# The middle one of a tile's three output stores issued from ScalarE's queue instead of SyncE's, in a pairwise product kernel

## The chip, the cores and the metric

One core of one Trainium2 chip. The metric is the device time of one execution in microseconds, the median of several runs. The profile is that of one execution; its times are counted from the start of its span.

## What is computed

The input is 4096 rows of 32 fields with 64 numbers each, in fp32, and a 64 x 64 matrix W for each of the 496 pairs of fields i < j. For each row and each pair, field i is multiplied by the pair's matrix, and the result elementwise by field j:

```python
v_i = feature_emb[:, idx_i, :]
v_j = feature_emb[:, idx_j, :]
proj = jnp.einsum('bpe,pfe->bpf', v_i, W)
return proj * v_j
```

The output has 4096 x 496 x 64 fp32 numbers, 520 MB, and is by far the largest thing that moves. The input has 33.6 MB, W 8.1 MB.

## The kernel before, in words

The 4096 rows are cut into 32 tiles of 128. All of W is loaded once by SyncE's queue (SP), in six pieces, and stays in SBUF. A tile of x is loaded by ScalarE's queue (ACT, line 208) into one of two buffers `x_rows`; the load of tile t + 1 is issued at the start of tile t, once all units of tile t - 1 are done.

TensorE (PE) turns x in four turns a tile (line 235), transposing 3 or 5 chunks of 128 columns into a PSUM slot, and ACT copies each turn to `x_turned` (line 213). The turns stand before steps 2, 10, 14 and 18 of the tile's 20 steps (`TURN_BEFORE`). The fourth, before step 18, turns chunks of the next tile, so it waits for the next x (line 288).

A step has two units, a lower one on PE's first 64 rows (line 266) and an upper one on the other 64 (line 275). A unit writes up to 1024 columns into one of four PSUM slots. VectorE (DVE) takes the 40 units of a tile in order and multiplies each slot by the fields j from `x_rows` into `stage` (line 313), counting them in `unit_done`.

`stage` holds one whole tile of output, 124 KB on each partition, once. It is cut into three places: place 0 (fields 0 to 5, complete after unit 11), place 1 (fields 6 to 12, complete after unit 26) and place 2 (fields 13 to 30, complete after unit 39). Each place goes out with one store, of 5.60, 5.05 and 5.60 MB. In the next tile DVE must wait, before its first write of a place, until that place's store of the tile before has landed (line 310): at unit 0 for place 0, unit 12 for place 1, unit 25 for place 2. The first tile is cut into six stores.

SP waits for the last unit of each place and issues the store, in the order 0, 1, 2 (lines 184 to 188):

```python
PLACE_FIELDS = [range(0, 6), range(6, 13), range(13, 31)]
FIRST_TILE_FIELDS = [range(0, 4), range(4, 6), range(6, 9), range(9, 13), range(13, 18), range(18, 31)]
```

At the end SP waits for all stores (line 196). The functions that the change touches:

Of the kernel before, what the change touches and what calls it, by code (L numbers as in the profile page):

```python
# [10 lines left out]
P = 128  # L11
# [7 lines left out]
def pairs_of(i):  # L19
    return FIELDS - 1 - i  # L20


def first_pair(i):
    return i * (FIELDS - 1) - i * (i - 1) // 2
# [31 lines left out]
UNITS = 2 * N  # L56
# [11 lines left out]
TURNS = len(TURN_BEFORE)  # L68
# [21 lines left out]
PLACE_FIELDS = [range(0, 6), range(6, 13), range(13, 31)]  # L90
PLACES = len(PLACE_FIELDS)
PLACE_OF_FIELD = {i: q for q, f in enumerate(PLACE_FIELDS) for i in f}
FIRST_TILE_FIELDS = [range(0, 4), range(4, 6), range(6, 9), range(9, 13), range(13, 18), range(18, 31)]
# [3 lines left out]
def columns_of(fields):  # L97
    a = first_pair(fields[0]) * EMBED
    return slice(a, a + sum(pairs_of(i) for i in fields) * EMBED)


def last_unit_of(fields):

    return max(2 * s + h for s in range(N) for h in range(2) for p in STEPS[s][h] if p[0] in fields)


def stores_before(t, place):

    return 16 * (FIRST_TILE_STORES_AT[place] + t - 1)
# [19 lines left out]
def build(nc, x, wt, out):  # L129
    with ExitStack() as ctx:  # L130
        def sbuf(name, shape):
            return ctx.enter_context(nc.sbuf_tensor(name, shape, F32))

        def sem(name):
            return ctx.enter_context(nc.semaphore(name))
# [4 lines left out]
        stage = sbuf("stage", [P, COLS])  # L140
# [11 lines left out]
        unit_done = sem("unit_done")  # L152
        stored = [sem(f"stored{place}") for place in range(PLACES)]
# [3 lines left out]
        def over_tiles(tile):  # L157
            for t in range(TILES):
                tile(t, t % 2, t == 0, t == TILES - 1)
# [5 lines left out]
        def place_of_turn(n):  # L165
            return 2 * TURN_BEFORE[n] + n
# [5 lines left out]
        def slot_at(place):  # L172
            return slots[place % SLOTS]

        def turn_number(t, n):

            return t * TURNS + n + 2
# [4 lines left out]
        @block.sync  # L182
        def _(sp):
            def tile(t, buffer, first, last):
                for fields in FIRST_TILE_FIELDS if first else PLACE_FIELDS:
                    cols, place = columns_of(fields), PLACE_OF_FIELD[fields[0]]
                    sp.wait_ge(unit_done, t * UNITS + last_unit_of(fields) + 1)
                    sp.dma_start(out[bass.ds(t * P, P), cols], stage[:, cols]).then_inc(stored[place], 16)

            for n in range(len(W_LOADS)):  # L190
                cols = slice(W_END[n - 1] if n else 0, W_END[n])
                sp.dma_start(w[:, cols], wt[:, cols]).then_inc(w_landed[n], 16)
            over_tiles(tile)

            for place in range(PLACES):
                sp.wait_ge(stored[place], stores_before(TILES, place))
# [8 lines left out]
        @block.scalar  # L205
        def _(act):
            def load_x(t, buffer):
                act.dma_start(x_rows[:, buffer, :], x[bass.ds(t * P, P), :]).then_inc(x_landed[buffer], 16)

            def evacuate_turned(count, n, slot):  # L210
                act.wait_ge(part_turned, count)
                a, chunks = TURN_PLACE[n], len(TURN_CHUNKS[n])
                nc.scalar.activation(x_turned[:, a:a + chunks, :],  # L213
                                     slot[:, :chunks * P].rearrange("p (g b) -> p g b", b=P),
                                     COPY).then_inc(x_turned_ready, 1)

            def tile(t, buffer, first, last):
                if not last:
                    if not first:

                        act.wait_ge(unit_done, t * UNITS)
                    load_x(t + 1, 1 - buffer)
                for n in range(TURNS - last):
                    evacuate_turned(turn_number(t, n), n, slot_at(place_of_turn(n)))

            load_x(0, 0)
            evacuate_turned(1, TURNS - 1, FIRST_TURN_SLOT)
            over_tiles(tile)
# [113 lines left out]
```

## Time and profile before

| | |
|---|---|
| time, median of 3 runs | 1334.97 us (1334.63 to 1335.17) |
| time of the profiled execution | 1334.19 us |
| its span | 1332.4 us |
| granted clock of TensorE, mean | 0.977 |
| busy: PE, DVE, ACT | 94%, 89%, 6% |
| DMA | 562.59 MB, mean 422 GB/s |
| read from and written to memory | 41.68 MB, 520.09 MB |

The span goes from the first to the last instruction; the time is that of the whole execution and is somewhat longer. The busy share of PE is that of pipelined instructions with modelled ends. The DMA share of a stretch is the mean busy share of the core's 16 DMA engines; packets are booked in one piece, so that short stretches can show more than 1. The queue named q1 holds what SP issues, q10 what ACT issues. In the views, SPq and ACTq stand for the sequencers of SP and ACT that issue a DMA.

### The profile page before, as it was taken

The page shows a single profiled execution, that of the slowest core. Times are in us where ns is not written, and L with a number is a line of the kernel's source. Part 1 is how long each engine was busy: PE and PEld are TensorE (multiplying, and loading weights), DVE is VectorE, ACT ScalarE, POOL GpSimd, SP SyncE. Part 2 cuts the span into 40 slices and gives each one's busy share as a digit, 9 for nine tenths or more (in the row PEclk, how much of TensorE's full clock was granted, in tenths as well). Part 3 has the DMA queues.
Part 4 walks back from the last instruction along what each step waited for, and adds up shares of the span by engine and source line. Part 5 has one row for each costly group of instructions (what it writes and reads, how often), then busy time and mean ns, then how long its engine had stood idle before and what let it go on. Part 6 is the DMA issues. An engine that isn't in the chain of part 4 may idle for free.

```text
span 1332.4 us, 12814 instructions
## 1 busy us (share of the span) xinstructions
PE 1252.7 (94%) x5376; PEld 642.2 (48%) x5376; DVE 1182.0 (89%) x1504; ACT 77.6 (6%) x129; POOL 0.7 (0%) x6
## 2 busy tenths in 40 slices
PE   7999999999999999999999999999999999999992
PEld 3554544544545454445444454544455444554541
DVE  5999999988989989899898998989989899998992
ACT  0000000000000000000000000000000000000000
POOL 0000000000000000000000000000000000000000
PEclk9999999999999999999999999999999999999996
DMA  9999999999999999999999999999999999999997
GB/s 394 429 421 440 424 434 421 433 424 435 427 433 433 426 426 431 425 427 432 402 439 424 426 428 413 420 433 410 433 410 440 425 412 436 416 419 425 422 430 312
DMA packets 19786, 562.59 MB, mean 422 GB/s; under 512 B 2193, under 2 KB 2193, under 8 KB 2449
## 3 DMA queue, kind: packets, MB, share of 16 engines
q1 hardware_dynamic: 15120, 528.23, 92.5%
q10 hardware_dynamic: 4608, 33.56, 6.0%
q8 instruction: 42, 0.69, 0.2%
q14 instruction: 16, 0.12, 0.0%
HBM read 41.68 MB, written 520.09 MB: 422 GB/s over the span
## 4 chain that ended last, share of the span: by engine, by line
DMA 46%; PE 41%; DVE 10%; issue 1%; DVEq 0%; ACT 0%
DMA out<-stage 46%; PE slot L275 20%; PE slot L266 19%; DVE stage L313 10%; PE slot L235 1%; DMA x_rows<-x 1%; DVEq L310 0%; DVEq L130 0%; ACT x_turned L213 0%
## 5 line engine op out<-in xcount | busy, mean ns | idle before, releaser
L313 DVE TENSOR_TENSOR stage<-slot,x_rows 128x512 f32<-128x512 f32 (+15 forms) x1504 | 1182.0, 854 | 127.5 <-PE slot L266 78.6
L266 PE MATMUL slot<-w,x_turned 64*128 64x512 f32 (+7 forms) x2432 | 1023.0, 549 | 45.1 <-DVE stage L313 44.6
L275 PE MATMUL slot<-w,x_turned 64*128 64x512 f32 (+7 forms) x2432 | 980.4, 541 | 1.2
L275 PEld LDWEIGHTS slot<-w,x_turned 64*128 64x128 f32 x2432 | 413.2, 189 | 390.0 <-DVE stage L313 237.5
L266 PEld LDWEIGHTS slot<-w,x_turned 64*128 64x128 f32 x2432 | 388.7, 189 | 220.3 <-DVE stage L313 145.7
L213 ACT ACTIVATE x_turned<-slot 128x384 f32<-128x384 f32 (+1 forms) x128 | 76.4, 597 | 1217.4 <-PE slot L235 1217.4
L235 PE MATMUL slot<-identity,x_rows 128*128 128x128 f32 x512 | 84.3, 287 | 8.5 <-DMA x_rows<-x 8.5
L235 PEld LDWEIGHTS slot<-identity,x_rows 128*128 128x128 f32 x512 | 53.8, 141 | 54.3 <-issue 32.4
L213 ACT ACT_TABLE_LOAD x1 | 1.3, 1283 | 1.2 <-PEq L335 1.2
L202 POOL TENSOR_SCALAR_AFFINE_SELECT identity<-identity 128x128 f32<-128x128 f32 x1 | 0.3, 292 | 0.2 <-POOL identity L200 0.2
L200 POOL MEMSET identity<- 128x128 f32 x1 | 0.2, 204 | 0.3 <-POOLq L335 0.3
L335 POOL MEMSET const-bfloat16-1.0<- 128x1 bf16 x1 | 0.1, 101 | 0.0
L335 POOL MEMSET const-uint8-127<- 128x1 uint8 x1 | 0.1, 101 | 0.0
L335 POOL MEMSET const-float32-0.0<- 128x1 f32 x1 | 0.1, 98 | 0.2 <-issue 0.2
L335 POOL MEMSET const-float32-1.0<- 128x1 f32 x1 | 0.1, 98 | 0.0
## 6 DMA issues: line engine op xcount, KB each, us to landing
out<-stage SPq DMA_DIRECT2D x62, 5472.0 KB, 25.5
out<-stage SPq DMA_DIRECT2D x31, 4928.0 KB, 24.8
x_rows<-x ACTq DMA_DIRECT2D x32, 1024.0 KB, 20.2
out<-stage SPq DMA_DIRECT2D x1, 3776.0 KB, 15.1
out<-stage SPq DMA_DIRECT2D x1, 2912.0 KB, 16.4
out<-stage SPq DMA_DIRECT2D x1, 2624.0 KB, 14.2
out<-stage SPq DMA_DIRECT2D x1, 2560.0 KB, 14.8
out<-stage SPq DMA_DIRECT2D x1, 2304.0 KB, 14.8
```

Source lines behind the costliest of these rows:

```text
L200: nc.gpsimd.memset(identity[:, :], 0.0).then_inc(identity_zeroed, 1)
L202: nc.gpsimd.affine_select(out=identity[:, :], in_=identity[:, :], compare_op=NOT_EQUAL, fill=1.0, base=0, pattern=[[-1, P]], channel_multi ...
L213: nc.scalar.activation(x_turned[:, a:a + chunks, :], slot[:, :chunks * P].rearrange("p (g b) -> p g b", b=P), COPY).then_inc(x_turned_read ...
L235: done = nc.tensor.transpose(slot[:, m * P:(m + 1) * P], x_rows[:, buffer, a:a + P], identity[:, :])
L266: done = nc.tensor.matmul(lower_slot[:, col:col + cols], x_turned[0:EMBED, PLACE_OF_CHUNK[CHUNK_OF[i]], :], w[0:EMBED, wcol:wcol + cols], ...
L275: done = nc.tensor.matmul(upper_slot[:, col:col + cols], x_turned[EMBED:P, PLACE_OF_CHUNK[CHUNK_OF[i]], :], w[EMBED:P, wcol:wcol + cols], ...
L313: done = nc.vector.tensor_tensor(stage[:, a:a + n], slot[:, col:col + n], x_rows[:, buffer, j * EMBED:j * EMBED + n], MULT)
L335: nc = bacc.Bacc("TRN2", target_bir_lowering=False, num_devices=1)
```

## The change

From the second tile on, the middle store of a tile (place 1) is no longer issued by SP. ACT issues it, after its third evacuation of turned x in the tile (n = 2), once unit 26 of the tile is done. ACT's queue has the load of the next x ahead of it. SP keeps the stores of places 0 and 2. The first tile's six stores stay on SP. The counts on the semaphores `stored` and the waits of DVE are the same.

```diff
-                for fields in FIRST_TILE_FIELDS if first else PLACE_FIELDS:
+                for fields in FIRST_TILE_FIELDS if first else PLACE_FIELDS[::2]:
                     cols, place = columns_of(fields), PLACE_OF_FIELD[fields[0]]
                     sp.wait_ge(unit_done, t * UNITS + last_unit_of(fields) + 1)
                     sp.dma_start(out[bass.ds(t * P, P), cols], stage[:, cols]).then_inc(stored[place], 16)
...
                 for n in range(TURNS - last):
                     evacuate_turned(turn_number(t, n), n, slot_at(place_of_turn(n)))
+                    if n == TURNS - 2 and not first:
+                        cols = columns_of(PLACE_FIELDS[1])
+                        act.wait_ge(unit_done, t * UNITS + last_unit_of(PLACE_FIELDS[1]) + 1)
+                        act.dma_start(out[bass.ds(t * P, P), cols], stage[:, cols]).then_inc(stored[1], 16)
```

## Rows read from the trace of the kernel before

**Rows 1.** The page: busy time with its share, packets, and the two large DMA queues.
```profile
PE 1252.7 (94%) x5376; PEld 642.2 (48%) x5376; DVE 1182.0 (89%) x1504; ACT 77.6 (6%) x129; POOL 0.7 (0%) x6
...
DMA packets 19786, 562.59 MB, mean 422 GB/s; under 512 B 2193, under 2 KB 2193, under 8 KB 2449
...
q1 hardware_dynamic: 15120, 528.23, 92.5%
q10 hardware_dynamic: 4608, 33.56, 6.0%
```

**Rows 2.** Table of waits of DVE: us in total, times, longest.
```profile
DVE stage L313 <- PE slot L266: 78.6, 197, 13.9
...
DVE stage L313 <- DMA out<-stage: 38.0, 22, 2.8
```

**Rows 3.** Timeline of SP, single store issues: start, duration.
```profile
627.92 0.33 SPq L188 DMA_DIRECT2D out<-stage  x1
642.96 0.33 SPq L188 DMA_DIRECT2D out<-stage  x1
...
1270.60 0.33 SPq L188 DMA_DIRECT2D out<-stage  x1
1283.11 0.33 SPq L188 DMA_DIRECT2D out<-stage  x1
1295.92 0.33 SPq L188 DMA_DIRECT2D out<-stage  x1
1309.55 0.33 SPq L188 DMA_DIRECT2D out<-stage  x1
```

**Rows 4.** The chain that ended last, 560 to 700: start, duration of store 2.
```profile
615.42 25.92 DMA out<-stage
...
657.62 24.60 DMA out<-stage
...
697.25 25.91 DMA out<-stage
```

**Rows 5.** Timeline of DVE; in brackets the idle time before and what ended it.
```profile
641.44 2.22 DVE L313 TENSOR_TENSOR stage<-slot,x_rows 128x512 f32<-128x512 f32 x3 [2.25 <-DMA out<-stage]
...
682.31 3.42 DVE L313 TENSOR_TENSOR stage<-slot,x_rows 128x512 f32<-128x512 f32 x5 [0.93 <-DMA out<-stage]
```

**Rows 6.** Windows: length, busy of five engines, clock, DMA share, GB/s.
```profile
643.00:645.00 2.00, 2.00 (x7) 1.37 (x7) 1.35 (x2) 0.00 (x0) 0.00 (x0) 0.50 0.81 350
1322.00:1330.00 8.00, 0.00 (x0) 0.00 (x0) 0.00 (x0) 0.00 (x0) 0.00 (x0) 0.50 0.11 49
1300.00:1322.00 22.00, 6.81 (x34) 3.65 (x30) 9.15 (x15) 0.00 (x0) 0.00 (x0) 0.76 0.99 428
```

**Rows 7.** DMA to landing: x; store 0 of 627.92; last store of all.
```profile
x_rows<-x ACTq DMA_DIRECT2D x32, 1024.0 KB, 20.2
...
DMA to landing us min/median/max: 26.7/26.7/26.7
...
DMA to landing us min/median/max: 22.4/22.4/22.4
```

**Rows 8.** Timeline of ACT: third and fourth evacuation of a tile, next x load.
```profile
640.50 0.49 ACT L213 ACTIVATE x_turned<-slot 128x384 f32<-128x384 f32 x1 [5.82 <-PE slot L235]
650.48 0.49 ACT L213 ACTIVATE x_turned<-slot 128x384 f32<-128x384 f32 x1 [9.49 <-PE slot L235]
657.63 0.36 ACTq L208 DMA_DIRECT2D x_rows<-x  x1
```

**Rows 9.** Windows with x in flight and without; first and last tile of eight.
```profile
451.80:471.80 20.00, 19.98 (x82) 9.52 (x82) 19.51 (x21) 1.41 (x2) 0.00 (x0) 1.00 1.01 428
472.80:490.80 18.00, 15.75 (x71) 9.24 (x69) 13.56 (x21) 0.98 (x2) 0.00 (x0) 0.91 0.99 425
...
942.80:962.80 20.00, 19.98 (x82) 9.51 (x82) 19.51 (x21) 1.41 (x2) 0.00 (x0) 1.00 1.01 431
963.80:981.80 18.00, 15.24 (x69) 8.96 (x67) 13.05 (x19) 0.98 (x2) 0.00 (x0) 0.91 1.01 434
```

## The prediction

> **What bounds the kernel now.** Start with the page. PE is busy 94% of the span and DVE 89%, which would point to PE, but the two DMA queues together took 92.5% and 6.0% of the time of 16 DMA engines: the transfers are as full as anything can be [rows 1]. The second view is the table of waits. DVE waits for a store to land 22 times, 38.0 us in all; the other large wait, 78.6 us for PE, is made of 197 short ones and one at the start [rows 2]. So some tiles are paced by stores. The third view, the issues of stores on SP's queue, gives the two paces. The last full tile runs free of such waits: 1270.60, 1283.11, 1295.92, 1309.55 [rows 3]. That is 12.5 us of computing from a tile's start to the first store (call it store 0), 12.8 to the middle one (store 1), 13.6 to the last (store 2), 38.95 in all. In the saturated part, three tile ends in the chain of waits lie at 615.42, 657.62 and 697.25 [rows 4]: 81.83 us for two tiles, 40.9 a tile. The transfers need 40.9, the computing 38.95, and DVE waits out the difference. It does so at unit 25, the first that writes place 2: 2.25 us in one tile, 0.93 in the next [rows 5]. Two tiles are 77.9 of computing, 3.2 of waits, and 0.7 left, which goes with a granted clock of 0.50 (the 1.2 GHz level) just after the longer wait [rows 6]; PE had idled with DVE.
>
> What a tile costs the DMA: 5.60 MB, 5.05 MB, 5.60 MB and 1.05 MB of x make 17.3 MB; spread over 40.9 us that is 13.25, 11.95, 13.25 and 2.5 us. The trace agrees: store 2 of 615.42 lands at 641.3, the store 0 behind it (issued 627.92, 26.7 us) at 654.6, 13.3 later [rows 4, 3, 7].
>
> One more reading matters. After 1322 the DMA share drops to 0.11 for 8 us, and the last store lands only at the end [rows 6]. 0.11 of 16 engines is one or two: a slowest engine runs some 8 us behind, and every landing is its landing. I take its queue as never empty from the first load to the end. Then the span is its work, and only a change of its work, its rate, or an empty queue moves the time.
>
> **The change, part by part.** Bytes, packets, number of transfers and instructions of PE and DVE: unchanged, 0. One 0.33 us issue a tile goes from SP to ACT, where an issue takes 0.37 [rows 3, 8]; SP only waits, so it gains nothing. On ACT the new wait (unit 26) stands behind the third evacuation of turned x and ahead of the fourth. In the trace these are at 640.50 and 650.48, and store 1 was issued at 642.96 [rows 8, 3]: ACT would wait 2 us and issue for 0.4, with 7.1 us to spare before the fourth. Queued behind it are that evacuation and the next x load, after which PE would wait; both are covered, 0. Without that cover (unit 26 done 7.1 us later) each further us would hold up the next tile's first unit. The first tile stays as it was. SP's last store no longer waits for unit 26, but unit 39 comes after it, 0.
>
> What moves is the order in which bytes leave. Now all stores are one file. Afterwards there are two: SP holds stores 0 and 2, ACT holds x and store 1. How two queues share an engine is shown by x: 2.5 us of transfer takes 20.2 us beside SP's stores [rows 7]. The 4608 packets of 32 loads are 144 each [rows 1], the 128 rows and one more for each of 16 engines. So an engine's share of x is 8 rows of 8 KB; its share of a store is 8 rows of 43.8 KB (39.4 for store 1), at 13.25/8 = 1.66 us a row. Row against row gives 8 x 1.66 + 2.5 = 15.8 us, with about 2 us of start and receipt 17.8; the measured 20.2 is a row or two of store more. So I take row against row. While both queues hold stores, SP gets 43.8/83.2 = 0.526 of an engine and ACT 0.474.
> Another unit of exchange would give another x: by whole shares of a transfer it would land either behind what is left of store 1, 8.2 + 2.5 + 2 = 12.7 us, or behind store 2 too, 26. The 20.2 are neither, and nearer to row against row.
> The Trainium skill, "DMA: Bandwidth & Descriptors", section "Queues, rings and completion order", has a DMA engine go round the queues it has work for and switch only between packets, of some 9 to 17 descriptors each; taken at its word a store's share of 8 rows would be passed whole. That is the fourth rival below; the sum is 1335 by the one and by the other.
>
> The consequence in the first saturated tile: store 0 had 26.7 - 15.0 = 11.7 us to go when store 1 was issued [rows 3, 7]. About 2 of them are receipt, 9.7 are transfer; at 0.526 they take 18.4, so it lands 20.4 after 642.96, at 663.4. DVE needs place 0 at 657.62, which now has 3.0 us in hand. It would stall 5.8 us at unit 0 of the next tile. While it stalls, nothing new is issued and the backlog falls, until the stall is only the difference of the paces, 40.9 - 38.95 = 1.95, say 2.
>
> That steady tile, as a ledger of the slowest engine, time 0 being the issue of store 2 and x. Store 0 must be through at about 1 and landed at 2. From store 1's issue at -13.6 that is 14.5 us at 0.526: 7.6 us of store 0 were left then. Adding 11.95, less 13.6: 5.9 left before 0. Adding 15.75: 21.7. Store 0 of this tile comes at 14.5 (7.2 left, then 20.4), store 1 at 27.3 (7.6 left): it closes. The lowest backlog is 5.9 us, where today it is 25.9 - 2 - 15.75 = 8.2. The other landings: store 1 has 11.95 - 0.474 x 13.6 = 5.5 left at 0, is through at 11.6 and lands near 13; needed at 14.5. x then takes 15.8, through at 27.4, landed near 29, or 31.5 if it stretches as today's. PE's turn needs it about 7.2 + 0.7 before the tile's end, by the fourth evacuation [rows 8], at 33. Store 2 is through at 20.3; needed at 27.3. All in hand, though x and store 1 by little.
>
> Even if one of these is late it is an exchange, not a loss: DVE can be held only 1.95 us a tile before the DMA sets the pace again, and what is left in the queues at the release outlasts the way to the next issue. After store 0: store 2 and x, 15.75, against 12.5. After store 1: what is left of x and store 2, and store 0, 13.25 or more against 12.8. After x: store 1, 11.95, against 8. So the slowest engine has no empty queue. Sum: 0 for instructions, +2 us a tile of stall at unit 0, minus 1.6 us a tile of stall and 0.35 of slow clock at unit 25 [rows 5], net 0 because both are the same difference of paces; at the end, store 2 is issued about 2 us later and lands about 20 instead of 22.4 us after its issue [rows 7]. The profiled execution has a span of 1332.4 and a time of 1334.19, 1.8 around it, and the median of the runs is 1334.97, 0.8 above. Nothing moves these: 1335.
>
> The unknown is the rate with two stores interleaved. Bounds from the nearest rows: over eight tiles, the 20 us with x in flight moved 431.4 GB/s on average and the 18 us without it 433.6 (the first and the last pair of the eight stand in [rows 9]), 0.5% less. On the other 21 us of a tile that would be 0.5% x 21 x 32 = 3.4 us. By the queues' own records x took 0.060 x 16 x 1332.4 / 33.56 = 38.1 us a MB and the stores 0.925 x 16 x 1332.4 / 528.23 = 37.3 [rows 1], 2% more; on store 1's 29% of the bytes that is 0.6%, 8 us. The other end: the lag of the slowest engine cannot be much more than the lowest backlog, or the others would have run dry; if it shrinks from 8.2 to 5.9, up to 2.3 us come off the end, and if it went altogether, 8. I take 0, as the difference of the windows is smaller than their scatter (425 to 438) and of the sign opposite to the lag's.
>
> **The rivals.**
> Interleaving costs rate (slower): place, every stretch with stores in both queues; price 3.4 to 8 us, 1338.4 to 1343. It decides once the packets take 0.2% longer, as the DMA has no slack. For it: both rows above. Against: those rows are about rows of 8 KB read from memory, not long rows written to it.
> The lag shrinks (faster): the fifteen other engines stop waiting for the slowest at the end; 1327 to 1333, over 0.2% only if more than 2.7 of the 8 us go. For it: the tail of the last store. Against: the slowest engine's own bytes are unchanged.
> x late at the fourth turn (slower): landed after 33, it would hold PE; it costs only past 33 + 1.95, and only if queues then run dry; each us beyond is 31 us. At 36, 1335 + 31 = 1366. For it: x stands behind 5.5 us of store 1 and took longer than row against row. Against: the queues are full while it waits.
> The change does nothing to the order: if an engine passes a queue's whole share before it switches, store 0 is through before store 1 starts, DVE's stall stays at unit 25, and the time is 1335.
>
> **How the numbers follow.** Forecast, stall moved and time kept: 0.48, with 1332.5 to 1337.5 as its own range. Order unchanged: 0.10. Interleaving dearer: 0.20. x late and queues dry: 0.05. Faster by lag or rate: 0.17. A measurement of this kernel tells about 0.2%, 2.7 us, from no change. So faster 0.17, same 0.58, slower 0.25. The range goes from 1330 (half of the faster case inside) to 1342 (most of the rate's case inside).
>
> **What would show it.** DVE's waits for stores move from unit 25, behind a 128x512, to unit 0, a 128x1024, some 27 or more of about 2 us; the saturated tile stays at 40.9 us; store 1 takes about 26 us to land, x 29 to 32 instead of 20; the last store lands 20 us after its issue; the two queues' shares still add up to 98.5%. It is wrong if they fall below 98%, if a tile takes other than 40.9 us, or if GB/s change by over 0.2%.

## The result, and the profile after

The changed kernel takes 1350.88 us (median of 5 runs, 1348.3 to 1353.46) against 1334.97 before: slower, ratio 1.0122 with an interval of 1.0111 to 1.0133. The profiled execution took 1350.88 us with a span of 1349.3, 16.9 more than before.

The page of the changed kernel, its lines on busy time, DMA queues and issues:

```profile
PE 1258.3 (93%) x5376; PEld 646.1 (48%) x5376; DVE 1183.3 (88%) x1504; ACT 77.8 (6%) x129; POOL 0.7 (0%) x6
...
DMA packets 19785, 562.59 MB, mean 417 GB/s; under 512 B 2192, under 2 KB 2192, under 8 KB 2448
...
q1 hardware_dynamic: 10656, 371.79, 64.7%
q10 hardware_dynamic: 9072, 189.99, 33.4%
...
out<-stage SPq DMA_DIRECT2D x62, 5472.0 KB, 24.9
out<-stage ACTq DMA_DIRECT2D x31, 4928.0 KB, 24.6
x_rows<-x ACTq DMA_DIRECT2D x32, 1024.0 KB, 26.8
```

The work is that of [rows 1]. The two queues' shares add up to 98.1% of a longer span, so the packets themselves took longer too: added up over the packet records they are 1323.2 us for each of the 16 DMA engines, 1312.6 before. Store 1 now stands in q10, and x takes 26.8 us to land, not 20.2. The table of waits of the changed kernel, against [rows 2]:

```profile
DVE stage L317 <- PE slot L270: 90.5, 165, 13.8
...
DVE stage L317 <- DMA out<-stage: 51.8, 17, 6.0
```

Fewer waits for stores than before, 17, but 13.8 us more of them, and up to 6.0 us each. DVE's idle time grew from 127.5 to 149.4 us and its busy time by 1.3, so the last store was issued 23.2 us later, at 1332.78 instead of 1309.55 [rows 3]. From there to the end of the span it was 16.5 us, not 22.9: 6.3 less, which leaves the 16.9. Where the waits are, in the timeline of DVE and ACT (the x loads mark the tile starts):

```profile
542.71 4.42 DVE L317 TENSOR_TENSOR stage<-slot,x_rows 128x1024 f32<-128x1024 f32 x4 [5.98 <-DMA out<-stage]
549.07 3.29 DVE L317 TENSOR_TENSOR stage<-slot,x_rows 128x1024 f32<-128x1024 f32 x3 [1.94 <-PE slot L270]
...
664.13 4.42 DVE L317 TENSOR_TENSOR stage<-slot,x_rows 128x1024 f32<-128x1024 f32 x4 [2.80 <-DMA out<-stage]
...
748.54 4.42 DVE L317 TENSOR_TENSOR stage<-slot,x_rows 128x1024 f32<-128x1024 f32 x4 [4.72 <-DMA out<-stage]
```
```profile
536.76 0.37 ACTq L208 DMA_DIRECT2D x_rows<-x  x1
583.48 0.37 ACTq L208 DMA_DIRECT2D x_rows<-x  x1
622.43 0.37 ACTq L208 DMA_DIRECT2D x_rows<-x  x1
661.37 0.37 ACTq L208 DMA_DIRECT2D x_rows<-x  x1
704.90 0.37 ACTq L208 DMA_DIRECT2D x_rows<-x  x1
```

The waits did move to unit 0, a 128x1024, as forecast. But they are not 2 us in every tile. The tile that starts at 536.76 waits 5.98 us and takes 46.7 us; the next two take 38.95 and 38.94, the pace of computing alone; then 43.5. The mean from the seventh tile's start to the last tile's is 41.6 us against 40.9 before. And a long wait costs more than itself: 46.72 is 38.95 + 5.98 + 1.8. The windows of the changed kernel (columns as in [rows 6]) show the 1.8, and how full the DMA was:

```profile
542.70:544.70 2.00, 0.71 (x4) 0.71 (x5) 1.99 (x2) 0.00 (x0) 0.00 (x0) 0.50 0.94 395
544.70:546.70 2.00, 2.00 (x6) 1.21 (x7) 2.00 (x3) 0.70 (x1) 0.00 (x0) 0.50 1.00 421
546.70:548.70 2.00, 2.00 (x6) 0.83 (x4) 0.43 (x1) 0.00 (x0) 0.00 (x0) 0.50 0.94 395
548.70:550.70 2.00, 2.00 (x12) 1.16 (x9) 1.63 (x2) 0.00 (x0) 0.00 (x0) 0.90 0.97 403
537.00:583.00 46.00, 40.00 (x166) 20.39 (x166) 36.56 (x47) 2.39 (x4) 0.00 (x0) 0.93 0.95 398
583.00:622.00 39.00, 38.44 (x170) 19.57 (x168) 36.98 (x48) 2.39 (x4) 0.00 (x0) 1.00 1.00 426
...
300.00:1300.00 1000.00, 949.53 (x4042) 488.34 (x4041) 889.27 (x1130) 57.39 (x96) 0.00 (x0) 0.96 0.99 418
```

PE stood still while DVE did; after that the granted clock is 0.50, the 1.2 GHz level, for some 7 us, and DVE waits 1.94 us for PE at 549.07. Twelve of the 17 waits for stores, those of 2.4 us and more, have such a fall behind them, and their tiles are 1.1 to 2.3 us longer than 38.95 and the wait, 21 us in all. In the kernel before, two tiles together pay 0.7 [rows 4, 5]. In the long tile the DMA moves 398 GB/s at a share of 0.95, in the short one behind it 426 at 1.00. Over 1000 us it is 418, where the kernel before moved 425:

```profile
300.00:1300.00 1000.00, 960.18 (x4110) 493.50 (x4108) 902.76 (x1149) 58.46 (x98) 0.00 (x0) 0.98 0.99 425
```

The trace also records each landing on each of the 16 DMA engines, and each packet. This is worked out from those records: when the first and the last engine had finished, for the transfers of the tile before it and for x, counted in us from the issue of x at the start of the tile (615.43 and 657.63 before; 704.90, 743.85 and 789.68 changed).

```
                tile length   store 0          store 1        store 2        x
before            42.2      -9.9 /  -1.7     1.8 / 11.7    17.2 / 25.9   17.3 / 20.2
before, next      39.6     -12.1 /  -3.0    -0.5 / 10.1    16.8 / 24.6   17.0 / 19.2
changed           38.9     -11.6 /  -0.6     0.9 / 10.6    16.8 / 22.7   17.0 / 26.6
changed, next     45.8      -9.2 /   4.6     2.5 / 15.1    17.9 / 25.5   18.0 / 33.0
changed, next     38.9     -12.3 /  -0.4     0.1 / 10.1    16.8 / 22.2   17.0 / 26.0
```

The landing that DVE waits for is that of the last engine, and it comes 5 to 14 us after the first in these stores. The engines are not spread evenly over that time: of store 2 of 657.63, in the kernel before, 12 engines land 16.8 to 17.0 us after the issue, the other four at 19.0, 20.3, 21.3 and 24.6. A few engines are behind, the rest are together in front. With store 0 the distance was 8 to 9 us and is now 11 to 14. The packets of two engines after the issue of store 1 at 691.27 in the changed kernel, in us from that issue (S0, S1: one row of store 0 or 1, end of it in brackets):

```
an engine in front   2 rows of S0 | first S1 at 1.7, 2.29 long | S1 S1 S1 S1 S1 S1 S1 (14.2), idle, store 2 from 14.5 on
an engine behind     4 rows of S0 | first S1 at 5.0, 1.46 long | S0 S1 S0 (11.2) S1 S1 ...
```

So rows do alternate one by one, as taken from x's 20.2 us in the prediction, but only on the engines that are behind. The others had all but finished store 0 and see no alternation at all. On the engine behind there is one delay more: store 0's last row ends at 11.2, but its landing is recorded at 13.0, as the small packet that reports it stands behind one more row of store 1. In the kernel before the same step takes 0.5 us.

### The profile page after: what moved, and what is told of

Read it like the earlier page. It is cut to its first block, busy times and chain, and to the rows that moved or that the text cites. A ratio compares the mean times of both kernels' runs of the same rounds, so it can differ in the third digit from the quotient of the medians.

```text
span 1349.3 us, 12814 instructions
## 1 busy us (share of the span) xinstructions
PE 1258.3 (93%) x5376; PEld 646.1 (48%) x5376; DVE 1183.3 (88%) x1504; ACT 77.8 (6%) x129; POOL 0.7 (0%) x6
## 4 chain that ended last, share of the span: by engine, by line
PE 49%; DMA 34%; DVE 15%; issue 1%; DVEq 0%; ACT 0%
DMA out<-stage 33%; PE slot L279 23%; PE slot L270 22%; DVE stage L317 15%; PE slot L239 3%; DMA x_rows<-x 1%; DVEq L314 0%; DVEq L130 0%; ACT x_turned L213 0%; DVEq L309 0%
## 5 line engine op out<-in xcount | busy, mean ns | idle before, releaser
L317 DVE TENSOR_TENSOR stage<-slot,x_rows 128x512 f32<-128x512 f32 (+15 forms) x1504 | 1183.3, 854 | 149.4 <-PE slot L270 90.5
L279 PEld LDWEIGHTS slot<-w,x_turned 64*128 64x128 f32 x2432 | 414.9, 190 | 370.4 <-DVE stage L317 218.1
L270 PEld LDWEIGHTS slot<-w,x_turned 64*128 64x128 f32 x2432 | 397.1, 190 | 215.2 <-DVE stage L317 118.3
L239 PE MATMUL slot<-identity,x_rows 128*128 128x128 f32 x512 | 89.7, 301 | 51.7 <-DVE stage L317 43.0
L239 PEld LDWEIGHTS slot<-identity,x_rows 128*128 128x128 f32 x512 | 57.6, 148 | 98.4 <-DVE stage L317 70.1
## 6 DMA issues: line engine op xcount, KB each, us to landing
out<-stage ACTq DMA_DIRECT2D x31, 4928.0 KB, 24.6
x_rows<-x ACTq DMA_DIRECT2D x32, 1024.0 KB, 26.8
out<-stage SPq DMA_DIRECT2D x1, 2912.0 KB, 16.5
```

The lines of the kernel that those rows point to most:

```text
L239: done = nc.tensor.transpose(slot[:, m * P:(m + 1) * P], x_rows[:, buffer, a:a + P], identity[:, :])
L270: done = nc.tensor.matmul(lower_slot[:, col:col + cols], x_turned[0:EMBED, PLACE_OF_CHUNK[CHUNK_OF[i]], :], w[0:EMBED, wcol:wcol + cols], ...
L279: done = nc.tensor.matmul(upper_slot[:, col:col + cols], x_turned[EMBED:P, PLACE_OF_CHUNK[CHUNK_OF[i]], :], w[EMBED:P, wcol:wcol + cols], ...
L317: done = nc.vector.tensor_tensor(stage[:, a:a + n], slot[:, col:col + n], x_rows[:, buffer, j * EMBED:j * EMBED + n], MULT)
```

## The experiments

Three theories stood at the start. A: store 0 lands late because its rows alternate with store 1's on the engines behind, and the other engines run dry meanwhile. B: issuing a large store from ACT costs by itself. C: it is x, which now shares its queue with store 1. Times are medians, each with its ratio to the kernel before, run beside it (1334.65 to 1334.87 in these comparisons).

**Both queues exchanged.** All three stores on ACT from the second tile on, x on SP from the third.

```diff
-                for fields in FIRST_TILE_FIELDS if first else PLACE_FIELDS:
+                for fields in FIRST_TILE_FIELDS if first else []:
...
+                    if n in (0, TURNS - 2) and not first:
+                        store(t, min(n, 1))
+                if not first:
+                    store(t, 2)
```

> From the second tile on all three stores of a tile are issued by ACT, in one file, and x by SP. Theory A (two stores in two queues alternate row by row on the DMA engines that are behind, store 0 lands late, DVE stalls at unit 0 and the other engines run dry): the stores are in one file again, so 1335 +- 3 us, stalls at unit 25. Rival B (a large store issued from ACT or its queue is what costs): all three cost, so 1351 or more.

Measured: 1335.05, ratio 1.0004 (0.9994 to 1.0013), 22 waits for stores of 37.3 us in all. B is out: three stores a tile from ACT cost nothing when they stand in one file.

**x to SP, store 1 stays on ACT.**

```diff
                 for fields in FIRST_TILE_FIELDS if first else PLACE_FIELDS[::2]:
...
+                if t + 2 < TILES:
+                    sp.wait_ge(unit_done, (t + 1) * UNITS)
+                    sp.dma_start(x_rows[:, buffer, :], x[bass.ds((t + 2) * P, P), :]).then_inc(x_landed[buffer], 16)
```

> As the changed kernel, store 1 on ACT's queue, but the load of x from the third tile on goes to SP's queue behind store 2. Theory A: store 1 still alternates with store 0, so 1346 to 1355 us, stalls at unit 0. Rival C (x waits behind store 1 in ACT's queue and comes late, or store 1 behind x): back to 1335 +- 3.

Measured: 1337.48, ratio 1.0019 (1.001 to 1.0028). A missed here: of the 16 us only 2.8 are left, though store 1 still alternates with store 0. DVE's timeline:

```profile
580.01 4.42 DVE L317 TENSOR_TENSOR stage<-slot,x_rows 128x1024 f32<-128x1024 f32 x4 [1.94 <-DMA out<-stage]
...
620.89 4.42 DVE L317 TENSOR_TENSOR stage<-slot,x_rows 128x1024 f32<-128x1024 f32 x4 [1.86 <-DMA out<-stage]
...
661.79 4.42 DVE L317 TENSOR_TENSOR stage<-slot,x_rows 128x1024 f32<-128x1024 f32 x4 [1.88 <-DMA out<-stage]
```

This is the steady tile of the prediction's ledger: 1.9 us at unit 0, tiles of 40.9 us, no fall of the clock behind the wait (40.9 - 38.95 - 1.9 leaves nothing). It exists; the change as made doesn't stay in it. Two reservations go with it. The profiled execution is the fastest of the ten (1335.57; the slowest 1338.28). And this kernel leaves the steady tile too, from 702.73 on, where the clock does fall behind a wait of the same size (DVE's timeline, then a window with columns as in [rows 6]):

```profile
702.73 4.42 DVE L317 TENSOR_TENSOR stage<-slot,x_rows 128x1024 f32<-128x1024 f32 x4 [1.90 <-DMA out<-stage]
```
```profile
704.00:712.00 8.00, 7.63 (x22) 5.04 (x24) 5.76 (x6) 0.70 (x1) 0.00 (x0) 0.57 1.00 431
```

That tile takes 43.0 us; the next has no wait and takes 38.9.

**Fewer bytes.** Fields 0 and 13 are left out of the stores from the second tile on (49 of 496 pairs aren't written), once in the kernel before, once in the changed one, so that the transfers need less than the computing.

```diff
-                    cols, place = columns_of(fields), PLACE_OF_FIELD[fields[0]]
+                    cols, place = columns_of(fields if first else fields[fields[0] in (0, 13):]), PLACE_OF_FIELD[fields[0]]
```

> The kernel before, with fields 0 and 13 left out of the stores from the second tile on (49 of 496 pairs are not written out, 1.6 of 17.3 MB a tile), so that a tile needs some 37.1 us of transfer against 38.95 of computing. All theories: no waits for stores, 32 x 38.95 us of computing, about 1334.4 - 38 of stalls - some 7 of the tail = 1285 to 1292 us. It is the reference for the next one.

> The changed kernel with the same fields left out of the stores. Theory A: store 0 has landed or nearly so when store 1 is issued, nothing alternates long, so within 0.3% of the run with fewer bytes and all stores on SP. Rival B (issue from ACT or its queue costs by itself, about 16 us over 31 stores): still some 16 us above it.

Measured: 1275.47 and 1275.54. The level was 10 us below the lowest expected one, the difference is 0.07. Neither has a wait for a store; those of the second:

```profile
DVE stage L317 <- PE slot L270: 71.6, 161, 14.1
...
PE slot L239 <- DMA x_rows<-x: 8.8, 1, 8.8
```

With slack on the DMA the order of the stores costs nothing.

**One file for all.** The kernel before with x on SP too, the added lines being those of the second experiment.

> All transfers in one file: the kernel before with the load of x moved to SP's queue behind store 2. Theory A with no second queue: nothing alternates at all; store 2 no longer gives rows to x and lands about 23.5 us after its issue instead of 25.9, so the stalls at unit 25 shrink; the DMA engines have the same work. 1328 to 1335 us. Rival B: the same as before, 1335. Rival C (x must come early): x lands about 26 us after its issue and is needed at 33, so no loss either way.

Measured: 1336.24, ratio 1.0011 (1.0001 to 1.002), not the gain that A allowed. In most tiles the waits split, 0.9 at unit 0 and 1.26 at unit 25, 48.4 us in all: with nothing alternating, the difference of the paces must still be waited out.

**Half of the middle store.** Fields 6 to 8 stay on SP, 9 to 12 go from ACT.

```diff
-                for fields in FIRST_TILE_FIELDS if first else PLACE_FIELDS:
+                for fields in FIRST_TILE_FIELDS if first else (PLACE_FIELDS[0], range(6, 9), PLACE_FIELDS[2]):
...
+                        cols = columns_of(range(9, 13))
```

> Half the dose: the middle store is cut in two, fields 6 to 8 (2.36 MB) stay on SP, fields 9 to 12 (2.69 MB) go out from ACT where the changed kernel issues its middle store. Theory A: the moved part takes about half as many bytes from store 0's engines, and part of store 0 is gone by then: a third to two thirds of the 16 us, 1339 to 1346. Rival B (per issue from ACT): the full 16, 1351.

Measured: 1335.76, ratio 1.0008 (0.9999 to 1.0017), which A missed too. Half the dose costs 1.1 us, a fifteenth and within the interval nothing, not half. The longest wait in it is 2.4 us, where the changed kernel has 6.0: the loss isn't in proportion to what alternates. The dose isn't the only thing halved, though: the part that stays on SP goes out 6.9 us before the part on ACT.

**Another store moved.** Store 0 to ACT behind x, with 1 and 2 on SP; then store 2 to ACT ahead of x, with 0 and 1 on SP.

```diff
+                    if n == 0 and not first:
+                        cols = columns_of(PLACE_FIELDS[0])
...
+                if not first:
+                    cols = columns_of(PLACE_FIELDS[2])
```

> Store 0 goes to ACT's queue behind x, stores 1 and 2 stay on SP. Theory A: store 0 alternates with store 2 on the engines that are behind, so store 2, which is the one that DVE waits for already, lands later: stalls at unit 25, longer than 2.25 us, and a loss like that of the change or more, 1345 to 1365. Rival B: the same loss as the change, 1351, whichever is moved, with the stalls left where the file order puts them.

> Store 2 goes to ACT's queue, ahead of x, stores 0 and 1 stay on SP. Theory A: store 2 alternates with what is left of store 1 on the engines that are behind, so store 1 lands later, it has 2.4 us in hand at unit 12: stalls at unit 12, 1340 to 1360. Rival B: 1351 with stalls at unit 25 as before.

Measured: store 0 moved 1333.87, ratio 0.9995 (0.9986 to 1.0004); store 2 moved 1375.88, ratio 1.0311 (1.0296 to 1.0326). Both expectations of A failed. With store 0 moved the pattern is mostly that of before, waits at unit 25 of 2.3 and 0.9 us in turn. Twice it breaks into free tiles and a wait of 4.2 us, the clock falling behind it:

```profile
973.93 2.22 DVE L317 TENSOR_TENSOR stage<-slot,x_rows 128x512 f32<-128x512 f32 x3 [4.18 <-DMA out<-stage]
```

That costs nothing: the span is 1332.4 as before. So one long wait between free tiles isn't a loss by itself.

With store 2 moved DVE waits for no store at all; PE waits for x:

```profile
PE slot L239 <- DMA x_rows<-x: 88.8, 15, 8.7
PEld slot L239 <- DMA x_rows<-x: 84.2, 14, 6.6
```

That is the prediction's rival of x late at the fourth turn, in another kernel: x stands behind the whole of store 2 and takes up to 37.2 us to land.

**x ahead of store 2.** As the last, but x is issued before store 2 on ACT.

```diff
                     load_x(t + 1, 1 - buffer)
+                if t > 1:
+                    store_last(t - 1)
```

> As the run with the last store moved to ACT (1375.9 us), but x is put ahead of store 2 in ACT's queue instead of behind it. There PE waited 88.8 us in 15 tiles for x. If that loss came from x standing behind a store in its own queue, x now lands at 18 to 21 us, PE has no wait for it, and the time is 1334 to 1342. If it came from store 2 alternating with store 1, it stays above 1350 with DVE's waits at unit 12.

Measured: 1360.57, ratio 1.0195 (1.0181 to 1.0209). x lands after 7.8 us (median), PE's waits for it are gone, and 15 of the 41 us with them. The others stay, now as waits of DVE for store 2 at unit 25, uneven as in the changed kernel; the expectation had them at unit 12:

```profile
579.83 2.22 DVE L322 TENSOR_TENSOR stage<-slot,x_rows 128x512 f32<-128x512 f32 x3 [4.42 <-DMA out<-stage]
...
662.28 3.54 DVE L322 TENSOR_TENSOR stage<-slot,x_rows 128x512 f32<-128x512 f32 x5 [2.64 <-DMA out<-stage]
```

**Store 0 in two.** Two semaphores for store 0, both halves issued after unit 11: in the changed kernel, and in the kernel before as its control.

```diff
-PLACE_FIELDS = [range(0, 6), range(6, 13), range(13, 31)]
+PLACE_FIELDS = [range(0, 3), range(3, 6), range(6, 13), range(13, 31)]
```

> The changed kernel with store 0 cut in two (fields 0 to 2 and 3 to 5), both issued after unit 11 as store 0 was, each with a semaphore of its own. DVE's first unit needs only the first half, its sixth unit the second, 5.5 us later. Theory A, narrowed by the first eight runs (what costs is that store 0 lands late, up to 6 us after DVE wants place 0, in uneven steps that let the queues run dry): the first half lands some 6 us earlier, the second is wanted 5.5 us later, so most of the loss goes, 1335 to 1341. Rival D (the DMA engines themselves are slower when large stores alternate): the loss stays, 1348 to 1353.

> The same cut of store 0 with all stores on SP as in the kernel before: the control of the run before this one. 1334 to 1337 by all theories, since there place 0 has 1 to 3 us in hand and the wait is at unit 25.

Measured: 1344.18, ratio 1.0069 (1.0056 to 1.0081), and 1335.94, 1.0009 (1.0001 to 1.0018). The cut takes 7 of 16 us off, fewer than expected. DVE still waits 50.7 us for stores, up to 5.8 at a time, now mostly for the second half, which lands up to 11.1 us into the tile. So relief at the point where DVE is held helps, and isn't the cure.

**x on a third queue.** x is loaded by GpSimd, with semaphores of its own.

```diff
+            for t in range(2, TILES):
+                pool.wait_ge(unit_done, (t - 1) * UNITS)
+                pool.dma_start(x_rows[:, t % 2, :], x[bass.ds(t * P, P), :]).then_inc(x_pooled[t % 2], 16)
```

> The changed kernel with x from the third tile on loaded by GpSimd, so in a third queue, with semaphores of its own. Store 1 stays alone on ACT, stores 0 and 2 alone on SP. If it is x's place in the file behind store 1 that costs (x late, store 1 behind x): x lands at about 20 us again, store 0 late by a steady 2 us, 1335 to 1339 as with x on SP. If it is that store 2 has to give rows to x and store 1 both, whichever queue x is in: 1345 to 1355.

Measured: 1336.36, ratio 1.0019 (1.0006 to 1.0032), single runs from 1334.74 to 1344.12. So x's place in the file with store 1 is what lifts the loss from 2 or 3 to 16 us, not where else x runs. x took 22.9 us here. In the profiled execution (1339.73) stalls of 2.4 to 3.4 us come in every second tile.

**More work.** By then the theory was another one, called E: the loss lies in the unevenness. E takes a tile without a wait to gain 1.95 us on the transfers, so that store 0 of a later one comes late, DVE stalls long, and the queues run dry after it. The remaining question was whether that is so or whether the transfers are dearer when large stores alternate (D). The test adds DVE work at unit 0 of each tile, small multiplications into a scratch area, so that computing comes near the transfers' 40.9 us and a tile without a wait no longer gains on them.

```diff
+                            if p == 0 and half == 0 and not first:
+                                for k, again in enumerate((64, 64, 64, 64, 64, 64, 64, 64)):
...
+                                    nc.vector.tensor_tensor(scratch[:, :again], slot[:, :again],
+                                                            x_rows[:, buffer, :again], MULT).then_inc(scratch_written, 1)
```

Eight of them in the changed kernel, eight in the kernel before, three in the changed kernel, eight in the kernel with x ahead of store 2:

> The changed kernel with MORE work: from the second tile on DVE first does eight 128x64 multiplications into a scratch area at unit 0, some 1.7 to 2 us a tile, 55 to 60 us over the run, so that computing takes about the 40.9 us that the transfers take. Theory E (the loss comes from unevenness: a tile without a stall gains 1.95 us of backlog, store 0 then lands 3 to 6 us later on the DMA engine that is behind, DVE stalls 5 to 6 us, the queues run dry after it): with nothing gained per tile there are no such jumps, and the kernel becomes faster, 1334 to 1341. Rival D (alternating large stores makes the transfers themselves slower, or the stalls are a steady need): no gain, 1350 or more.

> The same extra work in the kernel before, all stores on SP: the control. The transfers set the time there, so the extra work takes the place of DVE's 38 us of waits: 1333 to 1339 by both theories.

> A third of the dose: three such multiplications, 0.6 to 0.8 us a tile, in the changed kernel. Theory E: between the changed kernel and the full dose, 1340 to 1349. Rival D: 1350 or more.

> The full extra work in the kernel with the last store on ACT behind x (1360.6 us, stalls of up to 4.4 us at unit 25). Theory E: the same cure works on another order, 1336 to 1350. Rival D: 1360 or more.

Measured: 1352.08, ratio 1.0129 (1.0105 to 1.0153); control 1350.38, 1.0138 (1.0104 to 1.0173); three 1349.58, 1.0111 (1.0098 to 1.0124); x ahead of store 2 1355.03, 1.0149 (1.0133 to 1.0165). The dose was too high to decide: the control missed its expectation too. In both orders all waits for stores are gone and most tiles take 40.88 us, but seven in the middle take 42.3 to 43. There the clock fell, as these windows of the changed kernel with eight show:

```profile
500.00:540.00 40.00, 37.77 (x168) 19.16 (x167) 37.73 (x55) 2.39 (x4) 0.00 (x0) 1.00 1.01 430
540.00:580.00 40.00, 37.85 (x157) 20.03 (x153) 36.09 (x52) 2.06 (x4) 0.00 (x0) 0.91 0.97 404
```

Two things count. Both orders now take about the same, 1347.7 and 1347.5 us of span in the profiled executions, though their single runs scatter from 1345 to 1358 and 1345 to 1362. And the fourth kernel got faster by 5.5 us from 55 us more work of DVE and 7.5 us of idle time with it, the two intervals apart. The dose of three neither cured nor cost: 21 us more work, 1.3 us less time, within the changed kernel's scatter.

**Six instead of eight,** in the changed kernel and in the kernel before.

> The changed kernel with six instead of eight extra 128x64 multiplications a tile, some 1.5 us, so that computing takes 40.4 to 40.5 us against 40.9 of transfers. In the runs with eight, tiles took 40.88 us without any wait for a store in both orders, but for seven tiles in which the granted clock fell to 0.50 for 3 to 7 us and which took 42.3 to 43 us; those 12 us hid the answer. Theory E, with the clock as its amplifier (a free tile gains backlog, store 0 comes late, the stall is long enough for the clock to fall, which costs 1.8 us more, and the long tile empties the queues): a free tile gains only 0.45 us, stalls stay under 2 us, 1334 to 1341, though DVE has 46 us more work than in the changed kernel. Rival D: 1349 to 1352.

> The same six multiplications in the kernel before, the control: 1334 to 1337 by both theories, as the transfers set its time and DVE had 38 us of waits to fill.

Measured: 1339.16, ratio 1.0032 (1.002 to 1.0045), and the control 1339.93, 1.0035 (1.0023 to 1.0048), some 3 us above its expectation. The changed kernel with six:

```profile
L323 DVE TENSOR_TENSOR scratch<-slot,x_rows 128x64 f32<-128x64 f32 x186 | 41.3, 222 | 5.3
```
```profile
DVE stage L325 <- PE slot L272: 84.9, 161, 14.0
...
PE slot L272 <- DVE stage L325: 28.4, 95, 0.7
PE slot L241 <- DVE stage L325: 24.4, 31, 0.8
PE slot L241 <- DMA x_rows<-x: 8.6, 1, 8.6
```
```profile
300.00:1300.00 1000.00, 958.34 (x4095) 480.72 (x4095) 933.34 (x1291) 57.97 (x97) 0.00 (x0) 0.98 1.00 423
```

41.3 us of work and 5.3 of idle time around it are added, and the kernel is 11.7 us faster. No wait for a store is left. Tiles take 40.4 and 41.6 in turn, as the clock falls to 0.50 for 3.4 us in every second one in both orders, and the DMA is back at a share of 1.00 and 423 GB/s. In the order of the kernel before the same work costs 5 us. With it both orders are equal.

D is out as the price of the order: by the packet records, packets took 1325.5 us a DMA engine here and 1325.5 with x on SP, both more than the 1323.2 of the changed kernel, and both kernels are over 11 us faster than it. Most rows keep their usual length in alternation too. But the run is a weaker test of E than it was meant to be. With the falls of the clock a tile of computing takes 41.0 us on average, so DVE no longer runs ahead of the transfers at all, and store 0 lands 7 to 10 us before the tile's start. It shows, as the runs with fewer bytes do, that the order costs nothing once computing isn't the faster of the two. That small even waits would cost nothing either is shown by x on SP, not by this run.

## Why the prediction was wrong

The range of 1330 to 1342 missed by 9 us, and slower by over 0.2% had a chance of 0.25. By its steps:

**What bounds the kernel, and that one engine behind sets each landing:** held. The records of single landings show the last engine 8 to 11 us behind the first before. Following the engine that lands store 0 last through its packets (joined by end and start), it is idle less than 0.1 us a tile before, so in the kernel before its queue is indeed never empty.

**Instructions, ACT's wait, the issue from ACT:** 0 was right (stores exchanged, 1.0004; fewer bytes, 0.07 us apart).

**Row against row:** right on the engines behind. The prediction's ledger is that of the slowest engine, and fits it; the engines in front don't alternate. Of the four rivals "order unchanged" is therefore out. "Interleaving costs rate" has a true part: the packets took 10.6 us an engine more. 9.8 of that stand in rows over 0.2 us longer than usual, 571 such rows against 281, such as the first rows of over 2 us seen above. With x on SP it is 19.3 us in such rows and with six more multiplications 20.6, against 16.2 in the changed kernel, and both are faster: this isn't what sets the time. Its lower bound was also read from eight tiles; the same windows over all 13 tiles from 451.8 to 981.8 give 429.3 and 434.2 GB/s, 1.1% less with x in flight and not 0.5.

**The stall moves to unit 0 and is 2 us a tile:** the place was right, the size wrong, and this is the step that failed, in the prediction's words: "Even if one of these is late it is an exchange, not a loss: DVE can be held only 1.95 us a tile". That is the mean to which a balanced run would come. The kernel with x on SP sits at it. The changed kernel jumps: tiles without a wait, each of which gains 1.95 us of backlog, are followed by waits of 2.4 to 6 us. In the table of landings one tile without a wait moves the last engine's store 0 from -0.6 to 4.6 us, over twice the gain in backlog; over the trace such steps are 2.9 to 5.3 us. Each further row of store 0 that is still to go when store 1 is issued meets a row of store 1 too, which would make 1.95/0.526 = 3.7 of it; what makes the steps above that isn't shown. A single wait may thus be three times 1.95, and the argument that what is left outlasts the way to the next issue was made for 1.95. In its place the runs showed tiles of 38.9 to 46.8 us with a mean of 41.6 from the seventh on, where the prediction had 40.9 in every one. Added up, the waits for stores are not far off: 51.8 us, against some 27 of 2 us.

**No empty queue:** follows from that step, and very likely fell with it. The ledger's lowest backlog was 5.9 us, and a tile of 46.7 is 5.8 longer than 40.9, so it would use all of it up. The mean engine had no packet of the two queues for 26.1 us of the span in the changed kernel, 19.8 before, 8.3 with x on SP, 31.2 with x ahead of store 2 and 42.6 with store 2 ahead of x: the costly orders are those with the most. That the slowest engine itself ran dry is argued and not shown, as which engine is last changes from tile to tile in the changed kernel. The prediction's own sign, GB/s changed by over 0.2%, was met: 425 to 418 is 1.6%.

**The clock:** the prediction read the half clock behind a 2.25 us wait [rows 6], but priced none behind the new waits. Behind those of 2.4 to 6 us it is 1.1 to 2.3 us each, 21 us in all, a third of the overshoot in the longest tiles. Where the prediction took 0.35 us a tile of slow clock off, some twice that a tile is there.

**The tail:** forecast 20 us instead of 22.4 from the last issue to landing; it came to 15.9, and the engines finish almost together. The last store's first and last landing are 1.7 us apart, before 8.2. The rival of the shrinking lag was right in size, some 6 of 8 us, but the time had been lost before.

**x late at the fourth turn:** no wait of PE for x in the changed kernel behind the first load's, though x took up to 34.8 us on its last engine. The rival became real with store 2 ahead of x, at 41 us. x mattered otherwise than feared: sharing store 1's queue, it makes the waits of DVE more uneven. That this is so is shown by moving x alone, to SP (2.8 us left of 16) or to GpSimd (1.6 left). By which rows it does it isn't settled. What the runs show of the cause as a whole: it takes computing that is faster than the transfers, store 1 in another queue than stores 0 and 2, and x in the queue of store 1; take any one away and at most 3 us of the 16 are left. That the way leads over uneven waits and queues that run dry is the account that fits them best, and is argued: store 0 moved to ACT has two waits of 4.2 us between free tiles and loses nothing. How much of the loss is the clock and how much the landing wasn't separated.

**A reading that changes nothing:** the ledger has store 2 "needed at 27.3", which is when store 1 is issued, behind unit 26. Unit 25 needs it some 1.6 us earlier; store 2 was still in hand.

The Trainium skill's rule of the prediction, whole packets of some 9 to 17 descriptors before an engine turns to the next queue ("DMA: Bandwidth & Descriptors", "Queues, rings and completion order"), isn't what these records show: here each record, and each turn, is one row. How many descriptors a row is they don't tell. Its other part, that an engine goes round the queues with work, agrees with the row after row of the engine behind.

## What to carry to other kernels

Where transfers are the bound, a change of their order isn't free because their sum stays: ask how far one late landing can jump, and compare that jump, with the slow clock behind it, with the lowest backlog in the queues, not the mean stall. Price a landing by the engine that is furthest behind: the mean share of the DMA doesn't show that most engines are in front. Keep a small load out of the queue of a large store beside it. If waits come in bursts between free tiles, work added until computing takes as long as the transfers may make the kernel faster; it tells the price of an order from that of the transfers.

## What the runs showed of the hardware

- A row of 43,776 bytes takes 1.618 us on one DMA engine in most packets, one of 39,424 bytes 1.458, both also in alternation with another queue (changed kernel, median). The first row after a queue ran dry takes 1.9 to 2.6 us in the stretch behind 691.27.
- Of the 16 DMA engines 12 land a store within 1 to 2 us of one another and the last comes 6 to 11 us after the first (medians of a kind of store, in the kernel before and the changed one).
- A newly issued store got its first row on an engine behind only 5.0 us after its issue, after four rows of the store already in work (691.27 in the changed kernel).
- In the kernel before and the changed one the granted clock fell behind every DVE wait for a store of 2.23 us and more, at either place, and behind none of 1.96 and less. That is no safe bound: with x on SP it fell behind single waits of 1.70, 1.90 and 1.94 and not behind the others of that size. With eight extra multiplications at unit 0, PE is idle the same 2.2 us in all tiles, yet the clock fell in seven of them, at another time of the run in the other order: 12 us that no count of instructions shows.
- One execution of the kernel with x on GpSimd took 1344.12 us and another 1334.74: the order with small uneven waits is also the one that scatters. The kernel before, run beside it, stays within 0.1%.
